# A routed LoRA network: which block splits the up weights, and which multiplies by A1

## The diff under test

W1's and B1's splits move from the route's block to the slots' block (the tokens' split stays). The product with A1 moves from the slots' block to the route's, behind the router's product; it has a semaphore of its own for A1's load, and its PSUM tile is allocated outside both blocks. The sync engine still awaits the other loads in the route's block.

```diff
@@ def route(...)
             last.then_inc(s.product, 1)
+            if pe_work is not None:
+                pe_work(pe)
...
-def lora_slots(nc, k, a1):
+def lora_slots(nc, k, psv, s_product, split_high, split_low):
...
         def _(pool):
             nc.gpsimd.memset(z[:], 0.0).then_inc(s.zeroed, 1)
+            split_low(pool)
 
         @block.tensor
         def _(pe):
-            for p in range(PAIRS):
-                for c in range(CC):
-                    last = nc.tensor.matmul(psv[:, p, :], k.xnT[:, c, p * PT:(p + 1) * PT], a1[:, c, :],
-                                            start=(c == 0), stop=(c == CC - 1))
-            last.then_inc(s.product, 1)
-
...
         def _(act):
+            split_high(act)
             for n in range(4):
...
-            dve.wait_ge(s.product, 1)
+            dve.wait_ge(s_product, 1)
...
-        to_split = ((k.xs, k.xnT), (w1s, w1), (b1xs, b1x))
-
-        def high_parts(act):
-            for parts, src in to_split:
-                if src is w1:
-                    act.wait_ge(s.loaded, 16 * len(operands))
+        weights = ((w1s, w1), (b1xs, b1x))
+
+        def tokens_high(act):
+            nc.scalar.copy(k.xs[:, 0], k.xnT[:]).then_inc(s.high, 1)
+
+        def tokens_low(pool):
+            pool.wait_ge(s.high, 1)
+            nc.gpsimd.tensor_tensor(k.xs[:, 1], k.xnT[:], k.xs[:, 0], ALU.subtract).then_inc(s.low, 1)
+
+        def weights_high(act):
+            for parts, src in weights:
                 nc.scalar.copy(parts[:, 0], src[:]).then_inc(s.high, 1)
 
-        def low_parts(pool):
-            for n, (parts, src) in enumerate(to_split):
-                pool.wait_ge(s.high, n + 1)
+        def weights_low(pool):
+            for n, (parts, src) in enumerate(weights):
+                pool.wait_ge(s.high, n + 2)
                 nc.gpsimd.tensor_tensor(parts[:, 1], src[:], parts[:, 0], ALU.subtract).then_inc(s.low, 1)
-            pool.wait_ge(s.low, len(to_split))
...
+            pool.wait_ge(s.low, 1 + len(weights))
+
+        def slot_products(pe):
+            pe.wait_ge(s.a1_in, 16)
+            for p in range(PAIRS):
+                for c in range(CC):
+                    last = nc.tensor.matmul(psv[:, p, :], k.xnT[:, c, p * PT:(p + 1) * PT], a1[:, c, :],
+                                            start=(c == 0), stop=(c == CC - 1))
+            last.then_inc(s.slot_product, 1)
...
+                  awaited=(s.loaded, 16 * (len(operands) - 1)), pool_work=tokens_low, act_work=tokens_high,
+                  pe_work=slot_products)
+            lora_slots(nc, k, psv, s.slot_product, weights_high, weights_low)
```

More of the change, by code:

```diff
@@ L1159, in route @@
 def route(nc, k, tag, norm_tag, weight, bias, experts=8, loads=(), awaited=None,
-          pool_work=None, act_work=None, keep=None):
+          pool_work=None, act_work=None, pe_work=None, keep=None):
     N = PAIRS * experts
@@ L2356, in lora_slots @@
         z = sb(nc, ctx, "ls_z", [PT, 2, PAIRS, 128])
-        ps = pb(nc, ctx, "ls_ps", 1)
         pt = pb(nc, ctx, "ls_pt", 4)
-        s = sems(nc, ctx, "ls", "product onehot chosen weight scaled zeroed masked turned copied low summed")
+        s = sems(nc, ctx, "ls", "onehot chosen weight scaled zeroed masked turned copied low summed")
         block = ctx.enter_context(nc.Block())
-        psv = ps[0:PT, 0, :].rearrange("q (p n) -> q p n", p=PAIRS)
         @block.gpsimd
@@ L2562, in routed_lora @@
         b2 = sb(nc, ctx, "rl_b2", [PT, HID])
-        s = sems(nc, ctx, "rl", "loaded high low")
+        s = sems(nc, ctx, "rl", "a1_in loaded slot_product high low")
         operands = ((a1, "l_a1"), (w1, "l_w1"), (b1x, "l_b1x"), (b1, "l_b1"), (w2a2, "l_w2a2"), (b2x, "l_b2x"),
                     (b2, "l_b2"))
-        to_split = ((k.xs, k.xnT), (w1s, w1), (b1xs, b1x))
-        def high_parts(act):
-            for parts, src in to_split:
-                if src is w1:
-                    act.wait_ge(s.loaded, 16 * len(operands))
+        weights = ((w1s, w1), (b1xs, b1x))
@@ new lines, in routed_lora @@
+        with ExitStack() as inner:
+            ps = pb(nc, inner, "ls_ps", 1)
+            psv = ps[0:PT, 0, :].rearrange("q (p n) -> q p n", p=PAIRS)
+            route(nc, k, "r1", "ln5", t["r1_w"], t["r1_b"],
+                  loads=[(dst[:], t[name], s.a1_in if name == "l_a1" else s.loaded) for dst, name in operands],
+                  awaited=(s.loaded, 16 * (len(operands) - 1)), pool_work=tokens_low, act_work=tokens_high,
+                  pe_work=slot_products)
+            lora_slots(nc, k, psv, s.slot_product, weights_high, weights_low)
```

## What the kernel has to compute

```python
logits = x @ W_r.T + b_r                 # 8 experts; softmax, the two best per token
z  = x @ A1[e].T                         # rank 8 per expert
h  = gelu(x @ W1.T + b1 + SCALING * z @ B1[e].T)
y  = h @ W2.T + b2 + SCALING * (h @ A2[e].T) @ B2[e].T
out = sum over the two chosen e of weight[e] * y
```

## Where the time went without the edit

| what | us |
|---|---|
| median of three runs (3399.2 to 3405.24) | 3401.99 |
| the profiled execution, its time | 3408.52 |
| the profiled execution, its span | 3406.7 |
| TensorE busy | 2984.4 (88%) |
| route's block, first matmul to the block after | 3242.06 to 3266.06 |
| slots' block, its start to the end of its last instruction | 3266.06 to 3278.29 |
| network's block, its start | 3280.41 |
| A1's load, issue at 3242.01 to landing | 1.8 |
| router: `shifted` written at, exponential begins at | 3248.42, 3255.75 |
| slots: GpSimd's memset of `z` | 1.80 |
| slots: VectorE's first operation (`onehot`), beside that memset | 1.81 |
| slots: the same operation a second time, alone | 0.19 |
| slots: VectorE's small operations, start to end | 3266.10 to 3269.35 |
| granted TensorE clock, 3248 to 3280.4 / 3280.4 to 3283.8 / 3283.8 to 3310 | 0.50 / 0.53 / 1.00 |

### Its profile

How to read it: one execution, slowest core, us unless ns; L and a number is a source line. 1 busy time by engine, 2 the same in 40 slices (tenths; PEclk the granted TensorE clock), 3 DMA queues, 4 the chain that set the end, 5 groups by cost and what they waited for, 6 DMA issues and landing times. The chain is left out here.

```text
span 3406.7 us, 45201 instructions
## 1 busy us (share of the span) xinstructions
PE 2984.4 (88%) x14908; PEld 2215.0 (65%) x14908; DVE 1921.5 (56%) x2956; ACT 1217.5 (36%) x2028; POOL 1223.8 (36%) x962
## 2 busy tenths in 40 slices
PE   6989998989989888959768768999999999999768
PEld 4548646754855574539534337888888888888665
DVE  5755765576566652222366546666666666666451
ACT  2332332323233321111122325555555555555330
POOL 2304231431333040022123346655655565554110
PEclk9999899989998998969879889999999999999979
DMA  1250043015103406758426221212222121221110
GB/s 41 68 147 8 13 121 94 14 35 153 34 20 80 135 8 281 310 198 278 166 95 183 97 105 52 76 61 79 66 75 71 61 77 61 82 67 53 38 38 11
DMA packets 256700, 311.15 MB, mean 91 GB/s; under 512 B 84560, under 2 KB 191008, under 8 KB 250672
## 3 DMA queue, kind: packets, MB, share of 16 engines
q1 hardware_dynamic: 195760, 193.44, 17.8%
q10 hardware_dynamic: 55920, 77.12, 7.1%
q0 software_dynamic: 4800, 37.63, 3.2%
HBM read 237.62 MB, written 73.29 MB: 91 GB/s over the span
## 5 line engine op out<-in xcount | busy, mean ns | idle before, releaser
L2250 POOL TENSOR_TENSOR gx_krms_sb<-gx_kmean_sb,minus_half_sb 125x4 f32<-125x4 f32 x192 | 194.0, 1010 | 437.7 <-DVE gx_kmean_sb L2297 437.6
L2118 PE MATMUL gx_ps_k<-ga_wk_sb,ga_piece_sb 128*125 128x512 f32 x1152 | 320.9, 417 | 7.6 <-PEq L1804 6.6
L2141 PE MATMUL gx_ps_s<-gx_khalf_sb,gx_qhalf_sb 128*112 128x500 f32 x1152 | 296.3, 402 | 27.8 <-issue 16.9
L2171 PE MATMUL gx_ps_o<-gx_pT_sb,gx_val_sb 125*128 125x224 f32 x1536 | 314.7, 355 | 0.1
L2311 DVE TENSOR_REDUCE gx_negmax_sb<-gx_ps_s 112x1 f32<-112x1500 f32 x128 | 220.3, 1721 | 151.7 <-PE gx_ps_s L2141 151.6
L2171 PEld LDWEIGHTS gx_ps_o<-gx_pT_sb,gx_val_sb 125*128 125x128 f32 x1536 | 280.7, 190 | 0.5 <-ACT gx_pT_sb L2197 0.5
L2141 PEld LDWEIGHTS gx_ps_s<-gx_khalf_sb,gx_qhalf_sb 128*112 128x112 f32 x1152 | 196.4, 177 | 80.9 <-issue 23.5
L2270 POOL TENSOR_TENSOR gx_khalf_sb<-gx_kT_sb,gx_khalf_sb 128x1500 fp32r<-128x1500 f32 x64 | 217.1, 3392 | 80.1 <-ACT gx_khalf_sb L2237 80.1
L2118 PEld LDWEIGHTS gx_ps_k<-ga_wk_sb,ga_piece_sb 128*125 128x125 f32 x1152 | 208.9, 191 | 47.3 <-issue 6.9
L2295 DVE TENSOR_REDUCE gx_kssq_sb<-gx_ksq_sb 125x4 f32<-125x512 f32 x192 | 131.7, 686 | 187.6 <-ACT gx_ksq_sb L2206 186.2
L475 PE MATMUL gv_psv<-gv_wv_sb,gv_vraw_sb 128*128 128x512 f32 x480 | 223.6, 612 | 14.8 <-ACT gv_vstage_sb L483 13.0
(11 more groups left out here) (326 smaller groups left out, 5854.3 us busy)
## 6 DMA issues: line engine op xcount, KB each, us to landing
gx_val_sb<-values_hbm SPq DMA_DIRECT2D x64, 768.0 KB, 4.8
values_hbm<-gv_vstage_sb ACTq DMA_DIRECT2D x120, 256.0 KB, 2.1
ca_kv_sb<-c_ctx SPq DMA_DIRECT2D x16, 1536.0 KB, 10.7
ca_kvT_sb<-c_ctxT SPq DMA_DIRECT2D x16, 1500.0 KB, 14.8
ga_raw_sb<-x_ctxT SPq DMA_DIRECT2D x48, 500.0 KB, 5.4
gv_vraw_sb<-c_pieces ACTq DMA_DIRECT2D x60, 256.0 KB, 2.8
values_hbm<-fm_vstage_sb ACTq DMA_DIRECT2D x44, 256.0 KB, 2.5
scratch_q<-gq_qT_sb SPq DMA_DIRECT2D x8, 896.0 KB, 3.6
```

The source lines that it names most:

```text
L2118: last = nc.tensor.matmul(ps_k[0:KT, tile % 2, :], piece[:, slot, a, c, lo:lo + KT], wk[:, b, c, :], start=((c, a, b) == terms[0]), stop=( ...
L2141: last = nc.tensor.matmul(ps_s[0:PT, b, 0:KS], qhalf[:, j, of_q, 2 * h:2 * h + 2, :], khalf[:, h // 2 % 2, of_k, b * KS:(b + 1) * KS], sta ...
L2171: last = nc.tensor.matmul(ps_o[:, 0, 0:2 * PT], val[0:KT, h // 2 % 2, x, :], pT[:, x], start=(x == 0), stop=(x == NKT - 1))
L2250: nc.gpsimd.tensor_tensor(krms[:, tile % 2], kmean[:, tile % 2], k.minus_half[0:KT, 0:4], ALU.pow)\
```

## A guess before measuring

VectorE's chain was taken to set the router's block's end, with TensorE mostly idle. 11.2 us gained there less 3.6 us given back in the slots' block made 7.6 us: 3394.4 us, 3387.5 to 3399 in 8 cases of 10.

## On the chip

New time over old: 0.9979, so close to no change.

In interleaved runs the changed kernel took 3396.98 us (median of 18 runs, 3389.31 to 3405.7), the kernel before 3403.81 us (median of 18, 3395.54 to 3410.76). The ratio is 0.9979, with a 95% interval of 0.997 to 0.9988: about 6.8 us less, on a kernel whose single runs spread over some 15 us.

A forecast was written before the change was run, and what follows sets the result against it.

The forecast's parts named there:

- Faster by over 0.2%: Whole kernel: the outcome given a chance of 0.62, against 0.34 for within 0.2% and 0.04 for slower.
- The router's block, forecast 11.2 us shorter: Router's block: without the weight splits the slots' block starts near 3254.9 instead of 3266.1, 11.2 us gained.
- The order of events: Router's block: exponential follows `shifted` at 3248.4, ranks near 3253.2, A1's product ends near 3253.9, next block about 1 us later.
- the loads, forecast to land 10.9 us after the first matmul: Router's block: the loads were to land near 3253, before A1's product ends near 3253.9.
- The slots' block, forecast 3.6 us longer: Slots' block: GpSimd's subtractions delay VectorE's masks, so it takes 15.9 us instead of 12.2; 3.6 us given back.
- The mechanism: Slots' block: the first few small VectorE operations pass, the rest wait for both GpSimd subtractions, busy until 8.8 us.
- The row that the forecast named for it: Router's block: `prob` took 3.02 us, ending with GpSimd's subtraction, where a like operation took 0.2.
- The mis-sized term: Slots' block: masks start some 9.9 us after the block's start instead of 6.3, behind GpSimd's work until 8.8 us.
- up to 3.6 and 3 us more: Slots' block: extra gain, 3.6 us if VectorE slips past GpSimd, up to 3 by not waiting for the product.
- Nothing changes: Network's block: it starts as cold as before, clock 0.50, so no time is gained or lost there.
- The way in which the forecast saw the kernel slower: Network's block: TensorE at the low clock for its next 25 us too, about 12 us lost, 3407 us; slower 0.04.
- A1's product, forecast as part of the change's working: A1's 6.21 us product follows the router's product; in the slots' block VectorE no longer waits for it, until 3272.3 before.

## Afterwards

### Why the prediction held, and where its terms were off

**The main cause, shown.** The kernel gained because the weights' splits left the router's block. There they held the softmax twice: ScalarE's exponential stood behind copies that waited for the loads until 10.94 us after the router's first matmul, and GpSimd's subtractions then held VectorE and ran on until 19.7 us. Without them that block took 13.15 us instead of 24.00. With nothing but the exponential put ahead of the copies in the kernel before, it took 20.64 us, because the subtractions then ended it; the rest of the gain came from taking them out. With the splits' move alone, A1's product left where it was, the stretch from the router's first matmul to the end took 156.94 us, against 157.33 us with the whole change and 164.64 us before.

**The time.** Forecast were 7.6 us less, 3394.4 us, against a kernel before of 3401.99 us; measured were 3396.98 against 3403.81 us, 6.8 us less, and 7.31 us in the traces of one execution each. The range, 3387.5 to 3399, held it. That the two sums lie so close is partly luck: the router's block gave 0.35 us less than forecast, the slots' block cost 0.74 less, and the network's block and the store lost 0.68 that were put at nothing. Faster by over 0.2% was given 0.62; the measured 0.21%, with an interval of 0.12 to 0.30%, does not decide it.

**The router's block, forecast 11.2 us shorter: 10.85.** The order of events came as argued: the ranks were there 11.42 us after the first matmul, A1's product ended last, at 12.17 us, and the next block began 0.98 us later. The 0.35 us that are missing come from the router's product, which took 6.11 us where it had taken 5.59. That is not the change's doing: the granted clock was 0.50 there after and 0.55 before, and in the kernel before with only the exponential moved the same product took 6.11 us too. One step missed without harm: the loads, forecast to land 10.9 us after the first matmul, landed 12.0 us after it, 0.2 us ahead of the end of A1's product. With the product left in the slots' block, the router's block took 11.83 us; but there the router's product took 5.54 us and the loads landed at 10.55 us, so the difference of 1.3 us cannot all be put down to waiting for A1's product.

**The slots' block, forecast 3.6 us longer: 2.86.** The mechanism held: GpSimd held VectorE until an instruction of its own ended. (The row that the forecast named for it shows a `prob` of 3.02 us but not the 0.2 us it was compared with; `prob` took 0.23 us once the subtractions were gone.) With the low parts filled by ScalarE instead, which leaves the remainders out, the block took 11.13 us instead of 17.21. (The forecast's two block times, 15.9 and 12.2 us, differ by 3.7; its 3.6 is 9.9 less 6.3.) The mis-sized term is the time from the block's start to the masks, forecast 9.9 us and measured 9.29: the subtractions ended where they were expected, 8.84 us after the start, but the small operations left behind them took 0.45 us and not 1.1, a figure for which the forecast gave no row; one operation had passed between the two subtractions. The other 0.15 us are the change of blocks behind, 1.97 us instead of 2.12. The forecast also allowed up to 3.6 and 3 us more, 6.6 in all, if VectorE slipped past GpSimd; it did not slip past them as a whole, and with the subtractions gone 6.08 us came.

The Trainium skill says in "SBUF — State Buffer", section "SBUF: two separate sides", that VectorE and GpSimd share one pair of ports under an exclusive lock, which the instruction that comes first keeps for its whole length; a VectorE operation wants the pair when it runs in a two-port mode, or when it reads two tensors from SBUF beside a GpSimd instruction that reads SBUF. The traces here agree: a `TENSOR_SCALAR` and a `TENSOR_TENSOR` on 64 elements took 4.25 and 2.24 us beside GpSimd's subtractions and ended with them, while `TENSOR_REDUCE`, with one input, kept its 0.22 us beside the same subtraction. In which mode the `TENSOR_SCALAR` ran, the traces do not show.

**"Nothing changes" in the network's block: this step failed, by 0.68 us to the span's end.** The forecast said that this block starts as cold as before, and it does: the granted clock is 0.50 (1.2 GHz) ahead of it in both. But it rose later, which cost 0.40 us. While the block's first ten or so matmuls ran the clock was 0.53 before and 0.50 after, in the 6 us behind them 1.00 and 0.94, the third group of up matmuls, three of them, took 1.02 us where it had taken 0.77, and the up projection 40.45 us where it had taken 40.05. What sets the moment of the rise these runs do not settle. By TensorE's idle time ahead of the transposes in the slots' block, the up projection took 40.05 us behind 1.2 us (before), 40.10 behind 5.4 (ScalarE's copies in place of the subtractions), 40.45 behind 11.5 (the change) and 41.26 behind 17.4 (the product moved alone), but 41.11 behind 4.4 (the splits moved alone). The other 0.28 us came ahead of the store, which was issued 3.64 us behind the last VectorE operation where it had been 3.36. It was 3.64 us in all four kernels that move the splits, the product or both, and 3.36 in both that move neither, so it goes with the moved code; why, these runs do not show. The way in which the forecast saw the kernel slower, that the block runs at the low level for its next 25 us too, did not come (its 12 us lost against 7.6 gained make 3406.4 us, where it wrote 3407): from 3270.3 to 3296.5 the clock was 0.99.

**A1's product, forecast as part of the change's working, brought nothing here.** The forecast said that VectorE no longer waits for it, which is so, and let the subtractions take over, which they did. What it did not say is that the product could then have stayed: left in the slots' block, its 6.21 us ended 3.2 us before the masks could begin. Up to the network's block the kernel with the splits' move alone is 1.1 us shorter than the full change (29.24 us against 30.36, one trace each), of which 0.57 is the router's product at another clock; the whole kernels cannot be told apart (0.9978 and 0.9979 of the time before).

### What to carry to other kernels

Where all engines meet at a block's end, price a move for each block by whichever engine then comes last: in the kernel before, the exponential put ahead of the weights' copies made the ranks 11.6 us earlier and the block only 3.4 us shorter, because GpSimd was the next to be late. GpSimd's work beside a chain of small VectorE operations cost that chain whole GpSimd instructions: two operations of 0.2 us took 4.25 and 2.24 us. And two moves that each remove a wait need not add: taking away a wait of 3 us for a product was worth 3.2 us in its block with the subtractions elsewhere, and 0.2 us where VectorE was held for 9 us beside it.

### What the runs showed that was not expected

Between two GpSimd instructions that follow each other at once, one VectorE operation can pass, and its successor is held again: at 3255.78 `onehot` took 0.18 us between the two subtractions and `chosen` after it 2.24 us. It does not always: in the kernel with the splits' move alone none passed, and `onehot` itself was held, for 2.38 us. The masks began 9.29 and 9.48 us after the block's start.

The last load of the router's block, 112 KB, took 8.6 to 8.8 us from issue to landing in the three kernels that multiply by A1 in that block, and 7.5 to 7.8 us in the three that do not. The traces do not show why; in the kernel with the product moved alone it made the splits 0.6 us later.

The start of the router's first matmul, behind more than 3,200 us of code that none of these kernels changes, ranged from 3233.86 to 3247.12 us over the six traces. That is nearly twice what the change is worth, so a single span says nothing of it, and the stretch counted from that matmul does.
